# Graph convolution and mixture of experts on one core: nine destinations per counting batch in place of eight, and degrees from a column of ones

## The edit

A batch holds 9 destinations, so that a tile has 15 batches, the last with 2 destinations. The edges of a batch are cut into three equal shares, each one window of at most 128 edges; a share may hold any of 4, 5 and 4 neighbouring destinations, and the three overlapping ranges of destinations are added into one PSUM bank. A tile has 43 counting matmuls (28 of 196 columns, 14 of 245, one of 98) in place of 64 of 98 columns. The counts are copied to adj in their own order, so that adj lies by destination and then by block, and a sum matmul reads its weights with a step of 49 elements. The ring has 6 places, written three at a time. The degrees are no longer counted in the setup: the node table has a column of ones, the first sum matmul of a block in layer one is 257 columns wide, and VectorE takes the degree from that column before each mean. In the setup, two fine counts in place of four are made for each seventh, a new function (cut) works out the shares, and 21 windows in place of 28 are fetched.

```diff
-GRP = 2
-SUB = 4
-BATCH = GRP * SUB
-BPT = P // BATCH
+SUB = 3
+BATCH = 9
+BPT = -(-P // BATCH)
+TAIL = P - (BPT - 1) * BATCH
+SPAN = ((0, 4), (2, 7), (5, 9))
...
-FW = 448
-KW = GRP * NT
+FW = 4 * P
+KW = 5 * NT + 1
+WPT = (BPT - 1) * SUB + 1
...
-RING = 8
-WIDE = 2
+RING = 6
+WIDE = 3
...
+        def place(slot, j):
+            return (slot + j // WIDE) % 2 * WIDE + j % WIDE
...
             def evac(u, slot, j):
                 act.wait_ge(s_cnt, BPT * u + j + 1)
-                view = adj[slot].rearrange("p (a n) -> p a n", a=NT)[:, :, BATCH * j:BATCH * (j + 1)]
-                act.activation(view.rearrange("p a (s n) -> p a s n", n=GRP),
-                               cps[j % 2][:, 0:SUB * KW].rearrange("p (s a n) -> p a s n", s=SUB, n=GRP), ACT.Copy
+                n = (BATCH if j < BPT - 1 else TAIL) * NT
+                act.activation(adj[slot][:, BATCH * NT * j:BATCH * NT * j + n], cps[(slot + j) % 2][:, 0:n], ACT.Copy
                                ).then_inc(s_evac, 1)
...
-                for g in range(SUB):
-                    last = pe.matmul(cps[j % 2][:, g * KW:(g + 1) * KW], oh1[:, j % RING, g, :], oh2[:, j % RING, g, :],
-                                     start=True, stop=True)
+                r = place(slot, j)
+                spans = SPAN if j < BPT - 1 else ((0, TAIL),)
+                for g, (a, b) in enumerate(spans):
+                    last = pe.matmul(cps[(slot + j) % 2][:, a * NT:b * NT], oh1[:, r, g, :],
+                                     oh2[:, r, g, 0:(b - a) * NT], start=(g == 0), stop=(g == len(spans) - 1),
+                                     skip_group_check=True)
                 last.then_inc(s_cnt, 1)
...
                 for a in range(a0, a1):
-                    for h in range(2):
-                        last = pe.matmul(into[:, 0:D], adj[slot][:, a * P:(a + 1) * P],
-                                         table[:, a, h * D:(h + 1) * D],
-                                         start=(a == 0 and h == 0), stop=(a == NT - 1 and h == 1))
+                    block = adj[slot].rearrange("p (n a) -> p a n", a=NT)[:, a, :]
+                    width = D if layer else ONE + 1
+                    pe.matmul(into[:, 0:width], block, table[:, a, 0:width], start=(a == 0), stop=False,
+                              skip_group_check=True)
+                    last = pe.matmul(into[:, 0:D], block, table[:, a, LO[layer]:LO[layer] + D],
+                                     start=False, stop=(a == NT - 1), skip_group_check=True)
...
+            def cut(a, b):
+                v, n = slice(a, b), b - a
+                every = [GP, n, SUB]
+                dve.tensor_tensor(start2[:, v], cnt[:, 0, v], rowf_[:, 2, v], ALU.add)
+                ch.link(dve.tensor_tensor(total[:, v], cnt[:, 1, v], cnt[:, 0, v], ALU.subtract))
+                ch.link(dve.tensor_tensor(third[:, 0, v], total[:, v], share[:, v], ALU.mult))
+                dve.tensor_scalar(start2[:, v], start2[:, v], 2.0, None, ALU.mult)
+                ch.link(dve.tensor_scalar(third_i[:, 0, v], third[:, 0, v], float(SHARE - 1), None, ALU.add))
+                ch.link(dve.tensor_scalar(third_i[:, 1, v], third_i[:, 0, v], SHARE.bit_length() - 1, None,
+                                          ALU.logical_shift_right))
+                ch.link(dve.tensor_copy(third[:, 0, v], third_i[:, 1, v]))
+                dve.tensor_scalar(third[:, 1, v], third[:, 0, v], 64.0, None, ALU.mult)
...
+                if q in CUT_AT:
+                    cut(CUT_AT[CUT_AT.index(q) - 1] + 1 if CUT_AT.index(q) else 0, q + 1)
...
-            def degrees(q):
-                for i in range(BATCH):
-                    last = dve.tensor_scalar(junk[0:GP, i * WIN:(i + 1) * WIN], dl[:, q, i // GRP, 0:WIN],
-                                             float(i % GRP), 0.0, ALU.is_equal, ALU.add, accum_out=deg8[:, q, i:i + 1])
-                ch.link(last)
...
-                for k, (oh, ids, width) in enumerate(((oh1, iota, P), (oh2, iotak, KW))):
-                    half = [P, WIDE * SUB, width // 2, 2]
+                w, r = min(WIDE * SUB, WPT - j * SUB), place(slot, j)
+                for k, (oh, width) in enumerate(((oh1, P), (oh2, KW))):
+                    half = [P, w, width // 2, 2]
                     last = dve.tensor_tensor(
...
+            def degree(t, count, sums_done=None):
+                if sums_done is not None:
+                    dve.wait_ge(s_acc[0], sums_done)
+                ch.link(dve.tensor_scalar(deg[:, :], count, 1.0, None, ALU.max))
+                ch.link(dve.reciprocal(rdeg[:, bass.ds(t, 1)], deg[:, :]))
...
                     if post and j == M_AT - M_AT % WIDE:
+                        degree(t - 1, acc[1 - slot][:, ONE:ONE + 1], t)
                         mean(t - 1, 1 - slot, 0)
```

More of the change, by code:

```diff
@@ L35 @@
 NPAD = NT * P
-GRP = 2
-SUB = 4
-BATCH = GRP * SUB
-BPT = P // BATCH
-GPT = P // GRP
-NG = NT * GPT
+SUB = 3
[3 more added lines that the diff above has]
+SPAN = ((0, 4), (2, 7), (5, 9))
+NG = NT * BPT * SUB
+GPT = BPT * SUB
 NQ = 7
-GP = NT * BPT // NQ
+TPQ = NT // NQ
+GP = TPQ * BPT
 WIN = P
-WINX = WIN + 1
-FW = 448
-KW = GRP * NT
-KSTEP = 4
-COARSE = 16 * -(-(N_EDGES + WINX) // (16 * P))
+FW = 4 * P
+KW = 5 * NT + 1
+WPT = (BPT - 1) * SUB + 1
+LOOSE = 2
+SHARE = 512
+REST = N_NODES % P % BATCH
+REST_AT = N_NODES - REST
+assert 0 < TAIL <= 4 and SPAN[1][0] < REST < BATCH and N_NODES % P < (BPT - 1) * BATCH
+COARSE = 16 * -(-(N_EDGES + WIN) // (16 * P))
 E_ROWS = COARSE + 8
@@ L53 @@
 DST_PAD = 8191
-RING = 8
-WIDE = 2
+RING = 6
+WIDE = 3
+assert BPT % WIDE == 0 and RING == 2 * WIDE and BPT // WIDE % 2 == 1 and BPT % 2 == 1
+XW = 520
+ONE = D
+LO = (D + 8, D)
 XSCALE = 1024.0
@@ L74 @@
 LAG = 3
+CUT_AT = (0, 3, 6)
 HIGH_AT = (2, 10)
@@ L130, in part @@
             return v if dt == F16 else v.bitcast(dt)
[L132 to L137, removed]
+        xs = part(arena, 0, NT * XW).rearrange("p (t c) -> p t c", c=XW)
+        wfine = part(arena, NT * XW - 4 * NQ * FW, NQ * FW * 2, I32, GP).rearrange("p (q w e) -> p q w e", q=NQ, e=2)
+        assert NT * XW - 4 * NQ * FW >= 3 * QT * XW
+        hs = part(arena, NT * XW, NT * 512).rearrange("p (t c) -> p t c", c=512)
+        A0 = NT * XW + NT * 512
         adj = [part(arena, A0 + i * NT * P, NT * P) for i in range(2)]
         wts = arena[:, :].rearrange("p (e w) -> p e w", w=WE)
-        o = NT * 512
-        wd = part(arena, o, NQ * SUB * WINX * 2, I32, GP).rearrange("p (q s w e) -> p q s w e", q=NQ, s=SUB, e=2)
-        o += 4 * NQ * SUB * WINX
+        o = NT * XW
+        wd = part(arena, o, NQ * SUB * WIN * 2, I32, GP).rearrange("p (q s w e) -> p q s w e", q=NQ, s=SUB, e=2)
+        o += 4 * NQ * SUB * WIN
         wraw = [part(arena, o + i * 2048, 1024, F32) for i in range(2)]
@@ L150, in build @@
         erow = part(arena, o, 2 * (E_ROWS + 1), I32).rearrange("p (n e) -> p n e", e=2)
-        assert o + 4 * (E_ROWS + 1) <= NE * WE and EARLY * WE <= NT * 512
+        assert o + 4 * (E_ROWS + 1) <= NE * WE and EARLY * WE <= NT * XW
         work = sb("work", [P, 2 * 6656], F16)
@@ L170, in build @@
         sblk = part(work, 0, NQ * SUB * WIN, I32, GP).rearrange("p (q s w) -> p q s w", q=NQ, s=SUB)
[L171 to L176, removed]
+        dl = part(work, 2 * NQ * SUB * WIN, NQ * SUB * WIN, F16, GP).rearrange("p (q s w) -> p q s w", q=NQ, s=SUB)
+        J0 = max(3 * NQ * SUB * WIN, 5 * COARSE)
+        junk = part(work, J0, max(2 * FW, E_ROWS, COARSE))
+        iota_i = part(work, J0, KW, I32)
+        assert J0 % 2 == 0 and J0 + max(2 * FW, E_ROWS, COARSE) <= 2 * 6656 and KW <= FW and FW <= COARSE
         onehots = sb("onehots", [P, RING * SUB * (P + KW)], F16)
@@ L193, in build @@
         keyt = [sb(f"keyt{i}", [P, 2, GPT, 2], F16) for i in range(2)]
-        iota = sb("iota", [P, P], F16)
-        iotak = sb("iotak", [P, KW], F16)
+        iota = sb("iota", [P, KW], F16)
+        steep = sb("steep", [P, WIN], F16)
         ident = sb("ident", [P, P], F16)
@@ L198, in build @@
         ltri = sb("ltri", [P, P], F16)
-        bnd_i = sb("bnd_i", [GP, NQ, SUB], I32)
-        bnd = sb("bnd", [GP, NQ, SUB], F32)
+        node_i = sb("node_i", [GP, NQ], I32)
+        bnd = sb("bnd", [GP, 2, NQ], F32)
+        base3 = sb("base3", [GP, NQ, SUB], F32)
+        share = sb("share", [GP, NQ], F32)
         rowf_ = sb("rowf_", [GP, 3, NQ], F32)
-        cnt = sb("cnt", [GP, NQ, SUB], F32)
+        cnt = sb("cnt", [GP, 2, NQ], F32)
         row_i = sb("row_i", [GP, NQ], I32)
         lo_i = sb("lo_i", [GP, NQ, SUB], I32)
-        vj = sb("vj", [GP, NQ, SUB], F32)
-        deg8 = sb("deg8", [GP, NQ, BATCH], F32)
-        deg = sb("deg", [P, NT], F32)
+        total = sb("total", [GP, NQ], F32)
+        third_i = sb("third_i", [GP, 2, NQ], I32)
+        third = sb("third", [GP, 2, NQ], F32)
+        start2 = sb("start2", [GP, NQ], F32)
+        steps2 = sb("steps2", [GP, NQ, SUB], F32)
+        turn_i = sb("turn_i", [GP, TPQ], I32)
```

(131 more changed lines are left out.)

21 lines of the change are left out of this document (5 added, 16 removed).

## The computation

```python
def _sage_conv(x, src, dst, W_l, b_l, W_r):
    gathered = jnp.take(x, src, axis=0)
    summed = jax.ops.segment_sum(gathered, dst, num_segments=N_NODES)
    deg = jax.ops.segment_sum(jnp.ones_like(dst, dtype=x.dtype), dst, num_segments=N_NODES)
    mean_nb = summed / jnp.maximum(deg, 1.0)[:, None]
    return mean_nb @ W_l + b_l + x @ W_r
...
    h = jax.nn.relu(_sage_conv(x, src, dst, W1_l, b1, W1_r))
    h = _sage_conv(h, src, dst, W2_l, b2, W2_r)
...
x = x + gnn(layernorm(x))
x = x + moe_ffn(layernorm(x))      # 8 experts, top 2, gelu, 256 -> 1024 -> 256
```

## Where the time went without the edit

| | |
|---|---|
| time, median of 3 (lowest to highest) | 2304.81 us (2302.66 to 2306.32) |
| time of the profiled execution | 2302.43 us |
| span of the profile | 2300.7 us |
| granted TensorE clock, mean of the span | 0.987 |
| busy, PE | 2056.4 us (89%) |
| busy, DVE | 1492.4 us (65%) |
| busy, ACT | 1105.3 us (48%) |
| busy, POOL | 584.8 us (25%) |

### Its profile

How to read it: one execution, slowest core, us unless ns; L and a number is a source line. 1 busy time by engine, 2 the same in 40 slices (tenths; PEclk the granted TensorE clock), 3 DMA queues, 4 the chain that set the end, 5 groups by cost and what they waited for, 6 DMA issues and landing times.

```text
span 2300.7 us, 64137 instructions
## 1 busy us (share of the span) xinstructions
PE 2056.4 (89%) x21169; PEld 1807.2 (79%) x21170; DVE 1492.4 (65%) x4241; ACT 1105.3 (48%) x2006; POOL 584.8 (25%) x473
## 2 busy tenths in 40 slices
PE   0059999988989999999999999999299999999996
PEld 0048888777777888888888888888289999999996
DVE  6976676677677676444444444444377787777775
ACT  4456666567777655333333333333144444444443
POOL 3600000025555100022223222322223222322322
PEclk9999999999999999999999999999699999999998
DMA  8424444346556322264454445444553333333332
GB/s 178 123 58 150 174 157 166 120 156 218 204 205 213 129 112 97 78 235 155 151 170 156 153 151 173 155 151 148 121 184 48 48 47 49 49 47 50 46 50 33
DMA packets 135981, 293.86 MB, mean 128 GB/s; under 512 B 48272, under 2 KB 107792, under 8 KB 122624
## 3 DMA queue, kind: packets, MB, share of 16 engines
q1 hardware_dynamic: 90896, 209.13, 27.9%
q0 software_dynamic: 35808, 77.74, 14.2%
q10 hardware_dynamic: 9232, 6.44, 0.9%
HBM read 164.31 MB, written 128.96 MB: 127 GB/s over the span
## 4 chain that ended last, share of the span: by engine, by line
PE 75%; DVE 14%; issue 5%; DMA 3%; ACT 1%; SPq 1%; DVEq 0%; POOL 0%; ACTq 0%; POOLq 0%
PE bank L995 35%; PE bank L1206 12%; PE bank L1222 12%; DVE onehots L1414 6%; PE bank L1022 6%; PE bank L986 5%; PE bank L1008 1%; PE bank L1005 1%; DMA arena<-split_d 1%; PE bank L1193 1%; DVE work L1301 1%; DVE sel L1576 1%; DVE work L1285 1%; DMA arena<-in_x 1%; DVE i L1572 1%
## 5 line engine op out<-in xcount | busy, mean ns | idle before, releaser
L995 PE MATMUL bank<-arena 128*128 128x256 f16 x9604 | 1213.2, 272 | 0.0
L995 PEld LDWEIGHTS bank<-arena 128*128 128x128 f16 x9604 | 886.1, 98 | 89.3
L845 ACT ACTIVATE arena<-bank 128x392 f16<-128x392 f32 x784 | 378.2, 497 | 270.2 <-PE bank L986 257.5
L954 ACT ACTIVATE work<-bank,eb1T,cc 128x256 f32<-128x256 f32 x448 | 252.9, 565 | 330.5 <-PE bank L1206 329.8
L1206 PE MATMUL bank<-work,arena 128*128 128x256 f16 x2688 | 368.7, 274 | 1.1 <-DVE work L1679 1.1
L1222 PE MATMUL bank<-arena,work 128*128 x2688 | 366.2, 273 | 0.0
L986 PE MATMUL bank<-onehots 128*128 128x98 f16 x3136 | 272.0, 209 | 58.4 <-DVE onehots L1414 24.8
L986 PEld LDWEIGHTS bank<-onehots 128*128 128x128 f16 x3136 | 213.1, 99 | 108.5 <-DVE onehots L1414 49.5
L1222 PEld LDWEIGHTS bank<-arena,work 128*128 128x128 f16 x2688 | 263.1, 98 | 30.6
L1206 PEld LDWEIGHTS bank<-work,arena 128*128 x2688 | 261.7, 98 | 31.7 <-issue 1.3
L751 POOL DMA_INDIRECT out_nodes<-work,ml x112 | 175.5, 1567 | 431.3 <-DVE work L1697 383.6
(11 more groups left out here) (193 smaller groups left out, 1905.1 us busy)
## 6 DMA issues: line engine op xcount, KB each, us to landing
adj_d<-arena SPq DMA_DIRECT2D x47, 1568.0 KB, 5.4
arena<-adj_d SPq DMA_DIRECT2D x47, 1568.0 KB, 6.5
arena<-in_L_ffn_W SPq DMA_DIRECT2D x32, 512.0 KB, 6.0
work<-in_L_ffn_W POOLq DMA_DIRECT2D x32, 512.0 KB, 5.6
split_d<-work POOLq DMA_DIRECT2D x32, 512.0 KB, 4.8
work<-xs_d SPq DMA_DIRECT2D x56, 256.0 KB, 2.7
arena<-split_d POOLq DMA_DIRECT2D x5, 2048.0 KB, 10.7
arena<-in_x SPq DMA_DIRECT2D x7, 896.0 KB, 5.5
```

The lines of the kernel that those rows point to most:

```text
L845: act.activation(view.rearrange("p a (s n) -> p a s n", n=GRP), cps[j % 2][:, 0:SUB * KW].rearrange("p (s a n) -> p a s n", s=SUB, n=GRP), ...
L954: act.activation(gel[c % 2], hps[c % 4][:, 0:FT], ACT.Gelu, bias=eb1T[:, bass.ds(e, 1), c], scale=cc[:, 3:4]).then_inc(s_gel, 1)
L995: last = pe.matmul(into[:, 0:D], adj[slot][:, a * P:(a + 1) * P], table[:, a, h * D:(h + 1) * D], start=(a == 0 and h == 0), stop=(a == NT ...
```

## Expected

The prediction took TensorE alone as the chain in undisturbed first-layer tiles. From 2304.8 us it added 46 for counting, took off 12 for waits and 11 for setup, giving 2328 us, range 2300 to 2375.

## Timing with the edit

Change in run time: +0.79%.

| | before | after |
|---|---|---|
| time, median of 4 | 2305.57 us (2302.66 to 2308.55) | 2321.69 us (2319.59 to 2326.48) |
| time of the profiled execution | 2302.43 us | 2319.59 us |
| span of the profile | 2300.7 us | 2318.1 us |

The ratio is 1.0079 (95% interval 1.0067 to 1.009): the kernel became slower by 0.8%, 16 us.

A forecast was written before the change was run, and what follows sets the result against it.

The forecast's parts named there:

- price of counting: First layer, 48 tiles counted while sums run: more streamed columns add 0.97 us a tile on TensorE, 46 us in all.
- credit for waits: First layer: of 41 us in which TensorE waited anyway, 12 us absorb added counting; the ring has only two groups.
- One-hots as dear as before: First layer, VectorE: making the one-hots takes 9.9 us a tile both before and after the change.
- The shorter setup: Setup, VectorE: dropping 56 degree counts, busy 12.1 us, saves 11 us; new cutting eats about what halved fine counts give.
- The strided weights: Sum matmuls: 97 ns weight-load record is hidden behind 109 ns matmuls; each ns sticking out would add about 10 us.
- A faster kernel: First layer: all 41 us of TensorE's waits vanish under longer counting, giving 2299 us; chance of faster 0.15.

## Looking back

### Why the prediction was right, and where its terms were off

The kernel became slower by 16 us (2305.6 to 2321.7) where 23 were forecast. **The main cause is that the counting matmuls stream 9,016 columns a tile instead of 6,272, on an engine that is the whole chain in an undisturbed tile of the first layer** (one with no work on the expert weights beside it). Fewer matmuls (43 for 64) do not make up for it. With the counting matmuls cut to 147 columns each, 6,272 a tile, which leaves some counts out, and everything else of the change kept, the kernel took 2284.3 us, 0.9914 times the kernel before, and an undisturbed tile fell from 16.43 to 15.42 us. The added columns cost the first layer 40.9 us in all (834.1 us against 793.2). That the forecast came so near is in part luck: the price of counting was put too high, the credit for waits came out at nearly its size for a reason that holds for only a part of it, and a loss at the start of the layer was left out.

- *The price of counting.* The prediction took 46 us for it, 0.97 us a tile. An undisturbed tile went from 15.60 us in the mean to 16.43, so 0.83. A batch took 0.28 us, and 0.273 was expected, so the columns were priced rightly. The term was too large because the kernel before also lost time in two batches of each tile, and the prediction multiplied the undisturbed 0.18 us by 16. One, just ahead of the dense step (the matmuls with the layer's weights), took 0.33 us; the other, behind the eight sums that end a tile, took 0.24 and 0.34 by turns. That is 0.26 us a tile. The longer batches cover the first wait, which is back when the columns are cut (0.35 us instead of 0.19). The second is gone with the columns cut as well, so the longer batches are not the reason. The counting matmuls themselves went from 2.92 to 3.93 us a tile; with 0.26 us of waits less and 0.08 us more in the sums that makes the 0.83. The Trainium skill, "TensorE: Matmul & The Clock Gate", section "Back-to-back issue gap", gives N / 2.4 + 2.5 ns for an isolated matmul of N columns at full clock. An estimate by that formula is 84, 105 and 84 ns for the three matmuls of a batch, 273 in all, and the trace agrees with 0.28 us at a granted clock of 1.00.

- *What falls into waits.* 12 us were credited for added TensorE time that falls into waits. Between the first dense step and the undisturbed tiles a tile became 0.16 us longer in 16 tiles, while ScalarE squares expert weights, and 0.57 us longer in 15 tiles, while weights are split. Against 0.83 for each of these 31 tiles that is 0.67 x 16 + 0.26 x 15, about 14.6 us, so the size was nearly right. The mechanism was right for less than that. Beside the squares, TensorE used to wait about 0.7 us a tile, for copies of counts and for one-hots by turns. With the columns of before and the rest of the change kept, those 16 tiles took 248.3 us, 12.5 less than in the kernel before. An undisturbed tile became only 0.18 us shorter by that, which makes 2.9 us in 16. So some 9.6 us of waiting went away with nothing added to cover it. The added columns still cost 0.94 us a tile there, against 1.01 in an undisturbed one. What removed the wait was not tried by itself: the tile now ends on a short batch with 14 sums behind it, where there were eight, has 15 copies for 16, and gets its one-hots by threes. Beside the splitting the added columns cost 0.67 us a tile, so there about 5 us did fall into waits, as forecast. The reason given for stopping at 12, that a ring of two groups leaves less slack, did not hold in these tiles: beside the splitting the chain went from VectorE's one-hots (40.8% of it) to ScalarE, whose scaling of weights keeps the copies of counts waiting, and no wait for one-hots stands in it.

- *The start of the first layer.* It was not in the sum. While VectorE also splits the layer's weights, TensorE waits 3.6 us for one-hots where it waited 0.5, and the first counts and first tiles take 5.35 us more than before. With the columns of before 3.5 us of these stay, so most of it is not the columns. It fits the ring of two groups, but no run here had a deeper ring.

- *One-hots as dear as before.* That held: an undisturbed tile's one-hots took VectorE 8 x 1.17 = 9.4 us before and 4 x 1.98 + 1.59 = 9.5 us after. In undisturbed tiles VectorE is not in the chain, before or after.

- *The shorter setup.* 11 us were forecast and the first counting matmul came 10.55 us earlier. With the 56 degree counts put back as dead work it came 7.7 us later and the kernel took 2332.0 us. So the size was right but the shares were not: the degree counts gave 7.7 us where 11 were taken for them, and the rest of the setup gave 2.9 where nothing was. The prediction took busy time (12.1 us) for time on the path, and only five of the seven groups of counts, 7.9 us, stand in the chain of waits of the kernel before.

- *The strided weights.* They were held to be hidden, with a risk upwards. The record of a load grew from 98 to 142 ns, and behind a matmul of 256 columns that stayed hidden: the next sum starts 109 ns later, before and after. Behind a shorter matmul it does not: in the first layer the sum behind the tile's single counting matmul of 98 columns takes 0.13 us instead of 0.11, about 1 us in 48 tiles. The second layer, half of all loads, took 647.3 us after and 646.8 before from its first dense step to its last, and 646.7 with the counts copied back into the layout of before, where the weights lie packed and the loads were back at 98 ns. The Trainium skill, "SBUF — State Buffer", section "Door 1: The DMA port swizzle", says that accesses that leave a 16-byte line pay a penalty. The longer record fits that, and the measured times show that behind a matmul of 256 columns this penalty stayed covered.

- *Why it did not end faster.* A faster kernel needed all of TensorE's waits before counting, 41 us, to vanish. In the kernel after 31.7 us of such waits stand in the same stretch, and most of them are waits for another engine than before (25.4 us for ScalarE's copies, where 23.1 of the 41 were for one-hots).

Summed up from the two traces, the setup gave 10.55 us, the first layer took 29.9, and the rest gave 2.0, which is 17.4 us between the two spans. The forecast had 11, 34 and nothing. Why the splitting on GpSimd got shorter beside the new one-hots (3,398 to 2,448 ns) stays open.

### What to carry to other kernels

On an engine that is the chain by itself, count streamed columns and not instructions. Here overlapping ranges saved a third of the matmuls but added 44% of columns, and lost, as the smaller matmuls were hardly dearer by the column (45 ns for 98 columns, 109 ns for 256). Price a step by all of its instances in a period, not by the undisturbed one, since a wait that the new form covers or removes is part of the old price. Before crediting a gain to covered waits, ask whether the waits are still there without the added work: here most of those beside the squares were not. Where one layout serves a writer and a reader, give the step to the side that is hidden: here the step on TensorE's weight load cost less than 2 us, and writing the packed layout element by element with a step on ScalarE's copy cost 720 us. A third way was in the kernel before: it wrote the packed layout in runs of eight elements, 497 ns for 392.

### What the runs showed that was not expected

A ScalarE copy of 128 x 441 counts from PSUM to f16 took 540 ns when it wrote a row and 2,418 ns when it wrote with a step of 128 elements (256 bytes), 4.5 times as long. A TensorE weight load whose columns lay 98 bytes apart had a record of 142 ns against 98. Behind a matmul of 256 columns the spacing of the matmuls stayed at 109 ns; behind one of 98 columns the next sum took 0.13 us instead of 0.11, and behind one of 8 columns 146 ns instead of 108.
